# VectorE's order around the second aggregation: later weight splits and transposed incidence masks moved behind it

**Trace summary.** The page is one execution under the profiler, slowest core; times in us unless marked ns, Lnnn a source line. Parts: engine busy times, 40 slices in busy tenths (PEclk is TensorE's granted clock), DMA queues, the critical chain, the costliest instruction groups (busy, mean ns, idle before and its releaser), DMA issues.

```text
span 267.6 us, 4197 instructions; the slowest of 8 cores (263.2 to 267.6 us)
## 1 busy us (share of the span) xinstructions
PE 251.6 (94%) x1656; PEld 232.0 (87%) x1656; DVE 153.4 (57%) x407; ACT 82.0 (31%) x173; POOL 28.4 (11%) x38
## 2 busy tenths in 40 slices
PE   2799999989598999999999999999999999999993
PEld 2699999868598998888899999998888988899993
DVE  2377479899678845425886258888324511143434
ACT  4469204247002431112555105021127411150000
POOL 0000000000000000002144120142910000000120
PEclk9999999999689999999999999999999999999999
DMA  5999999600002000000000000000000000000112
GB/s 145 220 308 315 303 312 337 213 4 0 0 0 81 1 0 2 0 2 0 0 0 2 1 2 0 2 0 0 2 0 0 2 0 0 1 2 0 43 40 78
DMA packets 9556, 16.21 MB, mean 61 GB/s; under 512 B 960, under 2 KB 4672, under 8 KB 9536
## 3 DMA queue, kind: packets, MB, share of 16 engines
q1 hardware_dynamic: 9536, 15.94, 19.4%
HBM read 14.89 MB, written 1.05 MB: 60 GB/s over the span
## 4 chain that ended last, share of the span: by engine, by line
PE 78%; DVE 14%; DMA 3%; issue 2%; ACT 1%; SPq 1%; DVEq 0%; ACTq 0%
PE banks L453 59%; PE banks L663 6%; DMA xT_raw<-xT_dram 3%; PE banks L585 2%; PE banks L586 2%; PE banks L667 2%; DVE stats L989 2%; PE banks L518 1%; PE banks L520 1%; PE banks L519 1%; DVE slab L959 1%; DVE xres L1021 1%; PE banks L639 1%; DVE P_lo L937 1%; DVE stage L1095 1%
## 5 line engine op out<-in xcount | busy, mean ns | idle before, releaser
L453 PE MATMUL banks<-A_hi,slab 128*128 128x512 f32 x128 | 40.0, 391 | 0.1
L453 PEld LDWEIGHTS banks<-A_hi,slab 128*128 128x128 f32 x128 | 24.0, 188 | 5.4 <-DVE slab L937 0.3
L453 PE MATMUL banks<-W_hi,Q_hi 128*128 128x256 f32 x64 | 21.2, 332 | 6.5 <-DVE Q_lo L1062 5.0
L453 PE MATMUL banks<-A_lo,slab 128*128 128x512 f32 x64 | 24.9, 389 | 0.0
L760 ACT ACTIVATE std<-mv,eps 128x2 f32<-128x2 f32 (+2 forms) x24 | 7.1, 295 | 53.1 <-DVE mv L999 53.0
L453 PE MATMUL banks<-slab,A_hi 128*128 128x256 f32 x128 | 23.1, 283 | 0.0
L1410 POOL TENSOR_SCALAR stage<-stage,negm,rstd 128x512 f32<-128x512 f32 x8 | 6.2, 774 | 137.1 <-DVE rstd L1014 137.1
L453 PEld LDWEIGHTS banks<-W_hi,Q_hi 128*128 128x128 f32 x64 | 14.3, 223 | 7.1 <-DVE Q_lo L1062 5.0
L453 PE MATMUL banks<-W_lo,Q_hi 128*128 128x256 f32 x64 | 20.1, 315 | 0.0
L453 PE MATMUL banks<-W_hi,Q_lo 128*128 128x256 f32 x64 | 20.1, 314 | 0.0
L453 PEld LDWEIGHTS banks<-slab,A_hi 128*128 128x128 f32 x128 | 20.0, 192 | 0.0
(11 more groups left out here) (155 smaller groups left out, 673.9 us busy)
## 6 DMA issues: line engine op xcount, KB each, us to landing
A_raw<-adjT_dram SPq DMA_DIRECT2D x16, 256.0 KB, 10.9
slab_raw<-adj_dram SPq DMA_DIRECT2D x8, 512.0 KB, 14.2
W_raw<-weights_dram SPq DMA_DIRECT2D x9, 256.0 KB, 14.0
xres<-x_dram SPq DMA_DIRECT2D x1, 1024.0 KB, 15.6
xT_raw<-xT_dram SPq DMA_DIRECT2D x3, 256.0 KB, 7.8
out_dram<-xres SPq DMA_DIRECT2D x3, 256.0 KB, 2.1
rows_sb<-rows_dram SPq DMA_DIRECT2D x1, 640.0 KB, 10.1
ytmp<-diag_dram SPq DMA_DIRECT2D x1, 512.0 KB, 7.3
```

The costliest lines, as they stand in the source:

```text
L453: mm = nc.tensor.matmul(o, s, v, start=(start and i == 0), stop=(stop and i == len(passes) - 1), skip_group_check=True)
```

**Old kernel.**

| what | value |
|---|---|
| median of 3 runs | 268.21 us (266.5 to 269.02) |
| profiled execution | 269.35 us, span 267.6 us on the slowest core, 4 |
| spans of the 8 cores | 263.2 to 267.6 us |
| TensorE (PE) busy | 251.6 us, 94% of the span |
| VectorE (DVE) busy | 153.4 us, 57% |
| ScalarE (ACT) busy | 82.0 us, 31% |
| high halves of U, first three (ACT, end) | 63.87, 65.04, 66.44 us |
| last product of U before the linear layer (PE) | starts at 66.59 us, takes 0.28 us |
| 24 products of width 256 of the last U bank (PE) | first starts at 77.17, last at 79.90 us: one in 0.12 us |
| waits of PE for P_lo, 57 to 101 us | 3 waits, 4.0 us, longest 3.0 us |
| VectorE between its masks 11 to 15 of the transposes | waits of 0.94 us each for PE, one mask 0.43 us |

**Reference program.**

```python
x = _layernorm(x + _L0_gnn_ref(x, adj, L0_gnn_W), axis=-1)
x = _layernorm(x + _L1_gnn_ref(x, adj, L1_gnn_kernel, L1_gnn_bias), axis=-1)
x = _layernorm(x + _L2_gnn_ref(x, adj, L2_gnn_W1, ..., L2_gnn_b2), axis=-1)
x = _layernorm(x + _L3_gnn_ref(x, adj, L3_gnn_W1, ..., L3_gnn_b3), axis=-1)

def _L1_gnn_ref(X, A, kernel, bias):
    Ah = A + jnp.eye(A.shape[-1], dtype=A.dtype)[None, :, :]
    dh = jax.lax.rsqrt(jnp.sum(Ah, axis=-1))
    An = dh[:, :, None] * Ah * dh[:, None, :]
    out = jnp.einsum('bnm,bmf,fc->bnc', An, X, kernel) + bias
    return jax.nn.relu(out)

# in _L2_gnn_ref, used twice (weights W1, then W2 after a relu and a layer norm)
def hypergraph_conv(x, adj, W, b):
    H = (adj != 0).astype(x.dtype)
    w = adj.reshape(N, -1)[:, :C]
    xw = jnp.einsum('ncd,hd->nch', x, W)
    Dn = jnp.einsum('nce,ne->nc', H, w)
    Dn = jnp.where(Dn > 0, 1.0 / Dn, 0.0)
    Be = H.sum(axis=1)
    Be = jnp.where(Be > 0, 1.0 / Be, 0.0)
    m = Be[:, :, None] * jnp.einsum('nce,nch->neh', H, xw)
    out = Dn[:, :, None] * jnp.einsum('nce,neh->nch', H, m)
    return out + b
```

**Modification.** VectorE makes masks 3 to 5, then the low half of each of the first three U banks with masks 6 and 7 between them. The first six transposed masks move behind the last split of the second layer's output (`x2_split(3)`). The low halves of the four weights W_BETA and W_L2A move into the loop of transposed masks 10 to 13, one behind each mask. No instruction is added or taken away.

```diff
--- before.py
+++ after.py
@@ -1138,13 +1138,8 @@
             make_h(2)
             dve.wait_ge(bank_done.sem, bank_done.at(("beta", 0)))
             nc.vector.tensor_copy(betaW[:], psum(("beta", 0))[:, 0:F]).then_inc(psum_read.sem, psum_read.one(("beta", 0)))
-            make_h(3)
-            for i in W_BETA:
-                split_weight(i)
-            for n in range(4, NT):
+            for n in range(3, 6):
                 make_h(n)
-            for i in (W_L2A, W_L2A + 1):
-                split_weight(i)
 
             def x2_sum(g):
                 norm = ("x2", (2 * g, 2 * g + 1))
@@ -1176,10 +1171,11 @@
                 x2_invert(g)
                 apply(norm, [tile_(ytmp, t % 4) for t in norm[1]])
 
-            for c in HT_ORDER[:HT_AHEAD - NT // 2]:
-                make_ht(c)
-            for i in range(3):
-                u_split(i)
+            u_split(0)
+            make_h(6)
+            u_split(1)
+            make_h(7)
+            u_split(2)
             x2_sum(0)
             x2_gather(0)
             moments(("x2", (0, 1)), False)
@@ -1203,6 +1199,8 @@
             x2_apply(3)
             x2_split(3)
 
+            for c in HT_ORDER[:HT_AHEAD - NT // 2]:
+                make_ht(c)
             dve.wait_ge(back_hi.sem, back_hi.at(1))
             for c in range(NT // 2):
                 make_ht(c)
@@ -1223,6 +1221,8 @@
                 lo_edge("T", e, psum(("T", e))[:, 0:F])
             for c in HT_ORDER[HT_AHEAD:]:
                 make_ht(c)
+                if c - HT_AHEAD < 4:
+                    split_weight((*W_BETA, W_L2A, W_L2A + 1)[c - HT_AHEAD])
 
             def edges2():
                 for e in range(NT):
```

**Forecast.** TensorE was taken to bound the kernel (busy 94%), but to wait on VectorE where the change acts. The 3.04 us wait plus 2.4 us of low clock gave 5.4 us: 268.2 to 262.9 us, range 261.2 to 265.2.

**After the run.** Change in run time: -1.4%.

The kernel after takes 263.94 us (median of 4 runs, 262.6 to 264.66) against 268.25 us for the kernel before beside it (4 runs, 266.5 to 269.02). The ratio is 0.9855, 95% interval 0.9811 to 0.9898: 2.7 to 5.1 us less. The profiled execution took 263.49 us; its slowest core, number 5, spans 261.7 us, and the eight cores 258.4 to 261.7 us.

What follows compares the result with a forecast made beforehand.

Steps and rivals of the forecast that it cites:

- VectorE's queue: Ahead of the second low half: weight splits and transposed masks hold it up; the change takes out about 4.8 us.
- TensorE's wait of 3.0 us: Between the second aggregation's products and the linear layer: the 3.04 us wait for the second low half goes.
- the clock term: Linear layer behind the wait: clock stays up, so 24 products take 0.12 and not 0.22 us each, 2.4 us saved.
- What would be given back: Later VectorE work: six masks (2.0 us) fit an idle 2.68 us, four splits (2.9 us) fit waits between masks; about level.
- The 0.50 and 0.46 us waits near 80 us: TensorE waits near 80 us: they stay, as they hang on the normalisation chain.

**Why the prediction was right, and which term was too large.**

**What bounded the stage.** The prediction said that TensorE was held up not by the aggregation or by ScalarE but by VectorE's queue: about 4.8 us of weight splits and transposed masks that are needed much later stood ahead of the second low half. That is the main cause of the gain. TensorE's wait of 3.0 us there is gone on all eight cores, and the linear layer starts 6.77 us and not 9.94 us after TensorE's wait for the diagonal. This is 3.17 us of the 4.8 us by which the stage became shorter; the stage runs from that diagonal wait to TensorE's first product of the jobs `Z`. The 3.17 us are the wait and the overlap that it cost: a product takes 0.28 us from start to end, and without a wait the next one starts 0.12 us after it. With only the weight splits moved, the wait shrank to 0.25 us and the stage by 4.3 us; with only the transposed masks moved, to 1.0 us and by 3.5 us.

**The clock.** The prediction counted 2.4 us for 24 products at the low clock, and this term was too large. It was sized from core 4, where they took 5.29 us; on six of eight cores they took 4.4 to 4.5 us, and after the change 2.84 us, so the term is 1.6 us there and 2.5 us on two cores only. On the six, the granted clock was still 1.00 for the first products behind the wait and only about 16 of the 24 came at 0.21 us. The mechanism is shown: with TensorE kept busy on 24 throw-away products during the old wait, the linear layer started as late as before but ran at a granted clock of 1.00, and the stage fell from 39.47 to 37.95 us. The Trainium skill, page "TensorE: Matmul & The Clock Gate", section "What's actually happening", says that the clock gate follows how busy TensorE has lately been, and names two states, 1.2 and 2.4 GHz. The traces of this stage agree: the granted clock is 0.50 or 1.00 behind the waits, apart from windows in which it changes. The same section says that the moment of the change shifts with where the work falls against the gate's own cycle; this case fits that, with 4.4 or 5.3 us for the same products behind the same wait, but no run here tested it.

**The whole.** 3.0 + 2.4 = 5.4 us was forecast for the path and 4.8 us measured on six cores (5.8 and 6.0 us on the other two). The metric fell by 4.3 us between the medians (268.25 to 263.94 us), 2.7 to 5.1 us by the interval. The forecast of 262.9 us was 1 us low: 0.8 us of it is the clock term on the six cores, and the rest is within the interval.

**What would be given back.** The prediction counted nothing for this: the six masks would fit into VectorE's idle 2.68 us before the edge counts, and the weight splits into its waits among the later masks. That held. The idle time there is now 0.67 us, TensorE stands idle for 0.27 us before its first product of `Z` as before, and the rest of the kernel takes 167.1 to 167.2 us in both. The 0.50 and 0.46 us waits near 80 us stayed, as forecast.

**Which part of the change does it.** Moving the later work far enough back does it, not the new order by itself. With the low halves first but the weight splits and transposed masks directly behind them, VectorE took up the linear layer's output 3.5 us later than in the kernel after (5.17 us against 1.62 us behind the linear layer's start, one core of each). TensorE then waited 3.8 us at the fourth low half, with a low clock behind it, and the ratio was 0.999. With only the weight splits moved (2.8 us) 4.3 of the 4.8 us came, ratio 0.9847. With only the transposed masks moved (2.0 us), 3.5 us came, ratio 0.9874. Either is enough to make the wait so short that the clock stays up, so the two single gains (7.8 us) add to more than the whole: the 1.5 us of the clock are in both, and both together take 4.8 us of work out from ahead of a wait of only 3.0 us. The new order and the masks are worth 0.5 us on top of the weight splits.

**What to carry to other kernels.**

When the bounding engine waits for one that works off a queue in program order, ask of each thing ahead of the awaited item when it is first needed, and move it to where that engine idles anyway; putting it right behind the awaited item only moves the wait to the next one. Price a TensorE wait at its length plus the slow products behind it (none behind 1.0 us here, 1.6 or 2.5 us behind 3.0 us), and size the second part over all cores, not on the slowest. Measure a change in one stage between two fixed instructions, when the slowest core depends on how its start went.

**What the runs showed of the hardware that was not expected.**

- A wait of 0.99 to 1.03 us, with products back to back on either side, was followed by 24 products in 2.93 to 2.97 us on all eight cores, at a granted clock of 1.00 in the windows read. Elsewhere in the traces two single waits of 1.74 us (with only the weight splits moved, core 0, before 13.12 us) and 1.75 us (with only the transposed masks moved, core 2, before 57.46 us) also had full pace on either side. Behind waits of 3.0 and 3.8 us the clock fell to 0.50 on every core. Between 1.75 and 3.0 us no wait with full pace ahead of it was seen.
- Behind one and the same wait of 3.0 us the low clock began at different points: within the wait on two cores (the 24 products took 5.29 us), and on six only after TensorE had taken up work again, up to 1.2 us after (4.4 to 4.5 us). Behind the wait of 3.8 us the stage differed by 1.5 us between cores (38.01 to 39.48 us).
- TensorE's pace for products of width 256 was 0.12 us at a granted clock of 1.00 and 0.21 us at 0.50: the ratio is 1.8, not 2.
- At the start of the span the granted clock in the profile does not show the low pace. In the kernel after, core 5, products of width 256 come at 0.21 us from 10.80 to 15.87 us, and the window reads 1.00:

```profile
10.80 0.58 PE L453 MATMUL banks<-W_hi,Q_hi 128*128 128x256 f32 x1 [3.25 <-DVE Q_lo L954]
11.18 0.42 PE L453 MATMUL banks<-W_lo,Q_hi 128*128 128x256 f32 x1
...
16.03 0.28 PE L453 MATMUL banks<-W_hi,Q_hi 128*128 128x256 f32 x1
```
```profile
10.80:15.80 5.00, 5.00 (x23) 5.00 (x24) 3.77 (x6) 2.73 (x5) 0.00 (x0) 1.00 1.04 347
```

- Between the cores of one execution the stage begins up to 3.6 us apart (56.41 to 59.97 us before, 56.53 to 59.82 us after). This is nearly as much as the change is worth, and it does much to decide which core is the slowest. It comes from waits for the first inputs and from how long the first products run at the low pace. Before, core 4 waited 6.46 us in its first 13 us and core 7 5.14 us, and the low pace lasted until 17.6 us on core 4 and 11.1 us on core 7: 46 products against 22. An estimate from these rows is 1.3 us for the waits and 24 x 0.09 = 2.2 us for the pace, together about the 3.56 us between them.
